# P V directly in front of the scores in a graph transformer block: both transposes behind them, V four batches ahead, u's power two steps late

## The chip, the cores and the metric

The kernel runs on one core of one Trainium2 chip. The metric is the device time of one execution in microseconds (us); the kernel before takes 465.31 us, the median of 3 runs (465.2 to 465.61).

## The reference, cut to what matters

64 batches of 128 nodes with 256 features pass through two layers, all in float32. `adj` (128x128) is shared by all batches.

```python
qkv = (x @ w_qkv).reshape(b, n, 3, 8, 32).transpose(2, 0, 3, 1, 4)
attn = einsum('bhnd,bhmd->bhnm', q, k) * 32 ** -0.5
attn = softmax(where(adj == 0, -inf, attn))
o = einsum('bhnm,bhmd->bhnd', attn, v).transpose(0, 2, 1, 3).reshape(b, n, 256)
o = o @ w_proj + b_proj
t = x + o + layernorm(o) * gamma + beta
x1 = layernorm(t)
u = x1 + einsum('nm,bmd->bnd', adj, x1) @ weight + bias
out = layernorm(u)
```

## The kernel before, in words

The kernel is one software pipeline written out by hand. Every engine has a program of its own that runs a loop over steps `t`, from `FIRST = -6` to `B + 5` (L123), and in a step each engine handles several batches of different age. There is one step for each batch; engines are strictly in order and meet through semaphores only, so the place of an operation in its engine's step is its priority.

TensorE's step (L459 to L558), in order: the second half of K or Q (`k_or_q(t, 1)`, into `kq_bank`); the projection of batch t-3 into `w_bank` (7 matmuls, L471 and L472); the four transposes of heads 2 and 3 of each half of batch t-2 into `v_bank` (L482); the scores of batch t (16 instructions, L491), four heads at a time, each in its own quarter of the array's rows (32 rows by 128 columns), into four banks `s_bank0` to `s_bank3`; the other four transposes of batch t-2 into `kq_bank` (L500); the adjacency product of batch t-4 (4 instructions, L509) into `oy_bank`; V of batch t+1 into `v_bank` (6 matmuls, L521); the first half of the next K or Q; P V of batch t-2 (16 instructions, L544), four heads at a time, each in its own quarter of the columns (128 rows by 32 columns), into `oy_bank`; the product with `w_gnn` of batch t-4 into `v_bank` (6 matmuls, L557). K and Q are made for two batches at once, K in even and Q in odd steps. A product of split operands (`product`, L444) is six matmuls of 256 columns each: high by high, high by low and low by high, for two halves of the contraction.

Each bank is emptied by ScalarE or VectorE before TensorE writes it again, and `v_bank` is written three times in a step (transposes, V, w_gnn), `kq_bank` and `oy_bank` twice.

ScalarE (L250 to L300) takes exponentials in pairs per head group (`exps(j, b)`, L241: one ACTIVATE and one accumulator read for each of 2 tiles), empties `kq_bank` and `v_bank`, makes the high parts of o and y, the factor `gain` = 1 + gamma * rstd (L290) and the output (L274). Of the exponentials of batch t only head group 3 is taken in step t; groups 0, 2 and 1 are taken at the start of step t+1.

VectorE (L369 to L436) adds the mask and takes the minimum (`mask_and_min`, L356: two tiles for each head group), inverts the sums, makes the low parts (L315), and does the statistics (`bn_stats`, `bn_aggr`) and the element-wise work of the normalisations. GpSimd (L186 to L227) divides the probabilities (L182, two operations of 128x512), splits x transposed into a high and a low part (L193, L197), adds beta (L227) and b_gnn (L219), and raises the variances to the power -0.5: o's in L210, and in L206 t's of batch t-4 together with u's of batch t-5. That one operation waits for both moments.

SyncE issues all transfers (L128 to L168). The input buffers `x_in` and `xt_in` hold 3 pairs of batches. The fill also holds the set-up of the weights: the columns of `w_proj`, `b_proj`, `w_gnn` and `b_gnn` are centred on VectorE in step 1 (`center_weights`, L330), the high parts of `w_qkv` are made on ScalarE ahead of the loop (L246 to L248), the low parts on VectorE ahead of the loop (L361 to L365).

Of the kernel before, what the change touches and what calls it, by code (L numbers as in the profile page):

```python
# [10 lines left out]
def gnn_block_kernel(nc, x, x_t, adj, adj_cols, w_qkv, w_proj, b_proj, gamma, beta, w_gnn, b_gnn, out):  # L11

    B, N, D = x.shape
# [8 lines left out]
    HUGE = 3e38  # L24

    ctx = ExitStack()
    with ctx:
# [28 lines left out]
        x_in = sb("x_in", [128, 3, 2, D])  # L56
        xt_in = sb("xt_in", [128, 3, KC, 2, N])
        xt_hi = sb("xt_hi", [128, 3, KC, 2, N], F32R)
        xt_lo = sb("xt_lo", [128, 3, KC, 2, N], F32R)
        q_t, k_t = sb("q_t", [128, 2, KC, 2, N]), sb("k_t", [128, 2, KC, 2, N])  # L60
        v_sb = sb("v_sb", [128, 6, D])
        xb = sb("xb", [128, 4, D])

        probs = sb("probs", [128, 2, HC, KC, N])
        neg_max, row_sum, row_inv = (sb(n, [128, 2, HC, KC]) for n in ("neg_max", "row_sum", "row_inv"))
        probs_t = sb("probs_t", [128, 2, HC, KC, N])
        o_t_hi, o_t_lo = sb("o_t_hi", [128, 2, KC, N], F32R), sb("o_t_lo", [128, 2, KC, N], F32R)
        gain = sb("gain", [128, 2, D])
        t_sb = sb("t_sb", [128, 2, D])
        x1, x1_bias = sb("x1", [128, 2, D]), sb("x1_bias", [128, 2, D])  # L70
        y_t_hi, y_t_lo = sb("y_t_hi", [128, 2, KC, N], F32R), sb("y_t_lo", [128, 2, KC, N], F32R)
        u_sb = sb("u_sb", [128, 3, D])
        out_sb = sb("out_sb", [128, 4, D])

        o_raw, t_raw, u_raw = (sb(n, [128, 2, 9]) for n in ("o_raw", "t_raw", "u_raw"))
# [7 lines left out]
        xt_loaded, x_loaded = ([sem(f"{n}{i}") for i in range(3)] for n in ("xt_loaded", "x_loaded"))  # L83
        out_stored = [sem(f"out_stored{n}") for n in range(4)]
# [18 lines left out]
        o_stats, o_moments, o_rstd_made, gain_made = sem("o_stats"), sem("o_moments"), sem("o_rstd_made"), sem("gain_made")  # L103
# [5 lines left out]
        def real(b):  # L109
            return 0 <= b < B  # L110
# [4 lines left out]

        def kq_real(t):
            return 0 <= pair_of(t) < PAIRS
# [5 lines left out]
        FIRST, LAST = -6, B + 6  # L123
# [3 lines left out]
        def _(sp):  # L127
            def load_xt(p):  # L128
                sp.dma_start(xt_in[:, p % 3], x_t[p]).then_inc(xt_loaded[p % 3], 16)

            def load_x(p):
                sp.dma_start(x_in[:, p % 3], x[2 * p:2 * p + 2].rearrange("b n d -> n b d")).then_inc(x_loaded[p % 3], 16)
# [11 lines left out]
            load_x(0)  # L144
            sp.dma_start(beta_b[:], beta.partition_broadcast(128)).then_inc(beta_in, 16)
            sp.dma_start(wproj[:], w_proj.rearrange("(c p) e -> p c e", p=128)).then_inc(wproj_in, 16)
            sp.wait_ge(bias_zero, 1)
            sp.dma_start(bias_rows[0:2, :], b_proj.partition_broadcast(2)).then_inc(bias_in, 16)
            sp.dma_start(gamma_b[:], gamma.partition_broadcast(128)).then_inc(gamma_in, 16)
            load_xt(2)  # L150
            load_x(1)
            sp.dma_start(wgnn[:], w_gnn.rearrange("(c p) e -> p c e", p=128)).then_inc(wgnn_in, 16)
            sp.dma_start(b_gnn_b[:], b_gnn.partition_broadcast(128)).then_inc(b_gnn_in, 16)
            sp.dma_start(adj_t[:], adj_cols).then_inc(adjt_in, 16)
            load_x(2)

            for t in range(FIRST, LAST):
                if t % 2 == 1 and 3 <= (t + 9) // 2 < PAIRS:
                    sp.wait_ge(xt_lo_made, (t + 9) // 2 - 2)
                    load_xt((t + 9) // 2)  # L160
                if t % 2 == 1 and 3 <= (t + 3) // 2 < PAIRS:
                    sp.wait_ge(x_added, 2 * ((t + 3) // 2 - 2))
                    load_x((t + 3) // 2)
                if real(t - 6):
                    sp.wait_ge(out_made, t - 5)
                    sp.dma_start(out[t - 6], out_sb[:, (t - 6) % 4]).then_inc(out_stored[(t - 6) % 4], 16)
            for n in range(4):
                sp.wait_ge(out_stored[n], 16 * (B // 4))  # L168

        @block.gpsimd  # L170
        def _(pool):
# [7 lines left out]
            def normalise(i, b):  # L179
                p = probs[:, b % 2, 2 * i:2 * i + 2]  # L180
                pool.wait_ge(inv_made[i], b + 1)
                nc.gpsimd.tensor_tensor(  # L182
                    p, p, row_inv[:, b % 2, 2 * i:2 * i + 2, :, None].to_broadcast([128, 2, KC, N]),
                    ALU.mult).then_inc(normed[i], 1)

            for t in range(FIRST, LAST):  # L186

                if t % 2 == 1 and 0 <= (t + 5) // 2 < PAIRS:
                    p = (t + 5) // 2
                    pool.wait_ge(xt_loaded[p % 3], 16 * (p // 3 + 1))  # L190
                    if p >= 3:
                        pool.wait_ge(v_done, 2 * p - 4)
                    nc.gpsimd.tensor_copy(xt_hi[:, p % 3], xt_in[:, p % 3]).then_inc(xt_hi_made, 1)  # L193
                if t % 2 == 0 and 0 <= (t + 4) // 2 < PAIRS:
                    p = (t + 4) // 2
                    pool.wait_ge(xt_hi_made, p + 1)
                    nc.gpsimd.tensor_tensor(xt_lo[:, p % 3], xt_in[:, p % 3], xt_hi[:, p % 3].bitcast(F32),  # L197
                                            ALU.subtract).then_inc(xt_lo_made, 1)
                if 0 <= t - 4 <= B:
                    if t - 4 == 0:  # L200
                        pool.wait_ge(pool_set, 1)
# [381 lines left out]
```

## Time and profile before

| what | value |
|---|---|
| median of 3 runs | 465.31 us |
| the profiled execution's own time | 465.82 us |
| span of the profiled execution | 464.0 us |
| busy, TensorE matmul | 440.7 us (95%) |
| busy, TensorE weight load | 395.2 us (85%) |
| busy, VectorE | 394.3 us (85%) |
| busy, ScalarE | 402.0 us (87%) |
| busy, GpSimd | 356.9 us (77%) |
| chain that ended last, share of TensorE | 87% |
| mean granted TensorE clock | 0.965 |

The span runs from the first to the last instruction, and the execution's own time is 1.82 us longer. Matmuls are pipelined and their ends are modelled, so that a matmul row overlaps the next; what counts is the distance from one start to the next.

### The profile page before, as it was taken

To read this page: it belongs to the slowest core of one execution; us is meant where nothing else is said; L and a number is where in the kernel's file an instruction comes from. 1 tells how busy PE (TensorE), PEld (TensorE's weight loads), DVE (VectorE), ACT (ScalarE), POOL (GpSimd) and SP (SyncE) were. 2 spreads that over 40 slices of the span, in tenths; PEclk is the share of its full clock that TensorE was granted. 3 is DMA by queue.
4 is the path that set the end of the run, shared out by engine and by line. 5 is a ranking of instruction groups with operands and counts; after the bars stand their busy time and mean duration, and the time that the engine had idled before them with its cause. 6 is when DMAs were issued, how large, how long until landed. Compare 5 with 4: busy or idle time off the path is not lost.

```text
span 464.0 us, 14945 instructions
## 1 busy us (share of the span) xinstructions
PE 440.7 (95%) x4824; PEld 395.2 (85%) x4824; DVE 394.3 (85%) x1957; ACT 402.0 (87%) x1542; POOL 356.9 (77%) x457
## 2 busy tenths in 40 slices
PE   7789999999999999999999999999999999999762
PEld 7678889989898989899989999898989898997651
DVE  2858989898899989998989898989999899989752
ACT  4478999999999999999999999999999999999631
POOL 4268878888888888888898888888888888767731
PEclk9859999999999999999999999999999999999975
DMA  7310121222212221221212212222122111100000
GB/s 252 112 48 23 59 72 51 66 71 66 60 41 67 69 70 49 70 70 58 57 50 70 69 52 67 69 65 62 40 69 69 47 47 47 49 14 24 23 25 23
DMA packets 24689, 27.97 MB, mean 60 GB/s; under 512 B 2210, under 2 KB 20516, under 8 KB 24612
## 3 DMA queue, kind: packets, MB, share of 16 engines
q1 hardware_dynamic: 24612, 27.01, 19.2%
q8 instruction: 40, 0.66, 0.6%
q14 instruction: 37, 0.30, 0.2%
HBM read 18.61 MB, written 8.39 MB: 58 GB/s over the span
## 4 chain that ended last, share of the span: by engine, by line
PE 87%; DVE 6%; issue 2%; ACT 2%; POOL 1%; DMA 1%; SPq 0%; POOLq 0%; DVEq 0%
PE v_bank L448 22%; PE kq_bank L448 19%; PE w_bank L448 9%; PE s_bank L491 9%; PE oy_bank L544 8%; PE kq_bank L500 8%; PE oy_bank L509 6%; PE v_bank L482 6%; PE w_bank L471 2%; DVE s_bank L356 1%; DMA wqkv<-in_L_gnn_w_qkv 1%; POOL tu_rstd L206 1%; ACT probs L241 1%; DVE u_sb L432 1%; DVE t_raw L373 1%
## 5 line engine op out<-in xcount | busy, mean ns | idle before, releaser
L241 ACT ACTIVATE probs<-s_bank,neg_max 128x128 f32<-128x128 f32 x512 | 181.1, 379 | 0.0
L356 DVE CUSTOM_DVE_ANT_0 s_bank<-s_bank,block_add 128x128 f32<-128x128 f32 x512 | 132.4, 320 | 5.8 <-PE s_bank L491 5.8
L182 POOL TENSOR_TENSOR probs<-probs,row_inv 128x512 f32<-128x512 f32 x128 | 130.5, 1041 | 7.2 <-DVE row_inv L397 7.1
L241 ACT ACTIVATION_READ_ACCUMULATOR probs<-s_bank,neg_max 128x1 f32 x512 | 112.8, 220 | 0.0
L206 POOL TENSOR_TENSOR tu_rstd<-tu_mv,minus_half 128x2 f32<-128x2 f32 x65 | 45.7, 703 | 83.7 <-DVE tu_mv L381 83.4
L356 DVE DVE_READ_ACCUMULATOR2_ANT neg_max<- 128x1 f32 x512 | 71.4, 139 | 0.0
L448 PE MATMUL kq_bank<-xt_hi,wqkv_hi 128*128 128x256 f32 x256 | 52.3, 286 | 0.9 <-DVE wqkv_lo L315 0.8
L448 PE MATMUL kq_bank<-xt_lo,wqkv_hi 128*128 128x256 f32 x256 | 52.2, 286 | 0.0
L278 ACT ACTIVATE probs_t<-kq_bank 128x512 f32<-128x512 f32 x64 | 38.3, 598 | 15.9 <-PE kq_bank L500 15.6
L448 PE MATMUL kq_bank<-xt_hi,wqkv_lo 128*128 128x256 f32 x256 | 51.7, 284 | 0.0
L491 PE MATMUL s_bank<-k_t,q_t 32*128 32x128 f32 x1024 | 49.3, 299 | 1.5 <-ACT probs L241 1.5
L227 POOL TENSOR_TENSOR xb<-x_in,beta_b 128x256 f32<-128x256 f32 x64 | 47.9, 748 | 0.0
L491 PEld LDWEIGHTS s_bank<-k_t,q_t 32*128 32x128 f32 x1024 | 36.4, 187 | 13.0 <-issue 10.5
L219 POOL TENSOR_TENSOR x_bias<-x,b_gnn_c 128x256 f32<-128x256 f32 x64 | 47.0, 735 | 0.5 <-DVE x L400 0.5
L509 PE MATMUL oy_bank<-adj_t,x 128*128 128x128 f32 x256 | 40.9, 283 | 5.6 <-DVE x L400 5.5
L544 PE MATMUL oy_bank<-probs_t,v_sb 128*32 128x128 f32 x1024 | 41.7, 281 | 4.3 <-DVE y_t_lo L315 4.3
L315 DVE TENSOR_TENSOR o_t_lo<-oy_bank,o_t_hi 128x256 fp32r<-128x256 f32 x64 | 27.1, 424 | 19.4 <-ACT o_t_hi L299 19.1
L274 ACT ACTIVATE out_sb<-u_sb,tu_rstd 128x256 f32<-128x256 f32 x64 | 32.4, 506 | 12.0 <-POOL tu_rstd L206 11.9
L500 PE MATMUL kq_bank<-ident,probs 128*128 128x128 f32 x256 | 42.5, 289 | 0.0
L482 PE MATMUL v_bank<-ident,probs 128*128 128x128 f32 x256 | 39.4, 277 | 2.6 <-POOL probs L182 2.6
L197 POOL TENSOR_TENSOR xt_lo<-xt_in,xt_hi 128x512 fp32r<-128x512 f32 x32 | 41.5, 1298 | 0.2
L448 PEld LDWEIGHTS kq_bank<-xt_hi,wqkv_hi 128*128 128x128 f32 x256 | 39.8, 191 | 2.0 <-issue 1.1
(88 smaller groups left out, 1197.2 us busy)
## 6 DMA issues: line engine op xcount, KB each, us to landing
xt_in<-in_x_cols SPq DMA_DIRECT2D x32, 256.0 KB, 2.7
x_in<-in_x SPq DMA_DIRECT2D x32, 256.0 KB, 2.9
result<-out_sb SPq DMA_DIRECT2D x64, 128.0 KB, 1.9
wqkv<-in_L_gnn_w_qkv SPq DMA_DIRECT2D x3, 256.0 KB, 4.3
wproj<-in_L_gnn_w_proj SPq DMA_DIRECT2D x1, 256.0 KB, 5.6
wgnn<-in_L_gnn_weight SPq DMA_DIRECT2D x1, 256.0 KB, 5.6
beta_b<-in_L_gnn_ln_beta SPq DMA_DIRECT2D x1, 128.0 KB, 5.4
gamma_b<-in_L_gnn_ln_gamma SPq DMA_DIRECT2D x1, 128.0 KB, 4.9
```

The costliest lines, as they stand in the source:

```text
L182: nc.gpsimd.tensor_tensor(p, p, row_inv[:, b % 2, 2 * i:2 * i + 2, :, None].to_broadcast([128, 2, KC, N]), ALU.mult).then_inc(normed[i], 1)
L206: nc.gpsimd.tensor_tensor(tu_rstd[:, (t - 4) % 3, :, 0], tu_mv[:, (t - 4) % 3, :, 1], minus_half[:], ALU.pow).then_inc(tu_rstd_made, 1)
L219: nc.gpsimd.tensor_tensor(x1_bias[:, t % 2], x1[:, t % 2], b_gnn_c[:], ALU.add).then_inc(x1_biased, 1)
L227: nc.gpsimd.tensor_tensor(xb[:, b % 4], x_in[:, b // 2 % 3, b % 2], beta_b[:], ALU.add).then_inc(x_added, 1)
L241: last = nc.scalar.activation(probs[:, b % 2, j, c], s_bank[j][:, c * N:c * N + N], ACT.Exp, bias=neg_max[:, b % 2, j, c:c + 1], scale=-1. ...
L356: last = nc.vector.tensor_tensor_reduce(out=s, in0=s, in1=block_add[:], scale=-SCALE, scalar=HUGE, op0=ALU.add, op1=ALU.min, accum_out=neg ...
L448: last = nc.tensor.matmul(dest, parts_l[i](c), parts_r[j](c), start=start and n == 0, stop=n == len(terms) - 1)
L482: last = nc.tensor.transpose(v_bank[:, i * N:i * N + N], probs[:, b % 2, 2 + i // 2, i % 2], ident[:])
L491: last = nc.tensor.matmul(s_bank[j][:, c * N:c * N + N], q_t[32 * j:32 * j + 32, p, c, b], k_t[32 * j:32 * j + 32, p, c, b], start=True, s ...
L500: last = nc.tensor.transpose(kq_bank[:, i * N:i * N + N], probs[:, b % 2, i // 2, i % 2], ident[:])
L509: last = nc.tensor.matmul(oy_bank[:, c * N:c * N + N], x1[:, b % 2, 128 * c:128 * c + 128], adj_t[:], start=True, stop=True)
L544: last = nc.tensor.matmul(oy_bank[32 * j:32 * j + 32, c * N:c * N + N], v_sb[:, b % 6, first:first + 32], probs_t[:, b % 2, j, c], start=T ...
```

## The change

It writes the same operations in another order on every engine and in another step. All buffers become deeper. TensorE's new step, with the waits left out:

```diff
-        FIRST, LAST = -6, B + 6
+        FIRST, LAST = -10, B + 10
+    LATE = 2
+    XR, PR, VR, BR, SR, OR = 4, 3, 8, 8, 4, 4
+        def values_in(t):
+            return [] if t < 0 else [b for b in (range(5) if t == 0 else (t + 4,)) if real(b)]
...
+                if real(t):
+                    scores_of(t)
...
+                    transpose_probs(1, v_bank, t - 2)
...
+                    transpose_probs(0, kq_bank, t - 2)
...
+                    project(t - 3)
...
+                    transform(t - 6)
...
+                    aggregate(t - 5)
...
+                    k_or_q(t + 1, 0)
+                for b in values_in(t):
...
+                    values_of(b)
+                if kq_real(t + 1):
+                    k_or_q(t + 1, 1).then_inc(kq_done, 1)
...
+                    attend(t - 2)
```

`transform` is the product with `w_gnn` (now of batch t-6), `aggregate` the adjacency product (t-5), `attend` is P V. Within the scores the head groups come as 1, 2, 3, 0 (3, 0, 1, 2 before). In step 0 `values_of` runs for batches 0 to 4, each after the one before has been copied out of `v_bank`.

The other engines' steps, in the order of their calls and without the waits:

```
ScalarE, step t:
    t == 0: weights_high_part(2, wv_in)
    t == 1: high_part(wproj_hi[:], wproj_c[:])
    t == 3: high_part(wgnn_hi[:], wgnn_c[:])
    o_high_part(t - 3), normalise_u(t - 7)
    evict_probs(1, v_bank, t - 2), evict_probs(0, kq_bank, t - 2)
    exps(2, t), exps(1, t), exps(3, t)
    y_high_part(t - 5), o_factor(t - 3), exps(0, t)
    evict_values(b) for b in values_in(t), evict_k_or_q(t + 1)
VectorE, step t:
    t == 0: weights_low_part(3, 2)
    add_x(t - 4), o_low_part(t - 3)
    mask_and_min(1, t), mask_and_min(2, t), mask_and_min(3, t)
    t_statistics(t - 4), o_statistics(t - 3), t_aggregate(t - 4), o_aggregate(t - 3)
    add_x1(t - 6), invert_sums(0, t - 1), u_statistics(t - 6)
    mask_and_min(0, t), u_aggregate(t - 6), y_low_part(t - 5), scale_o(t - 3)
    invert_sums(1, t), normalise_t(t - 4)
    t == 0: center_w_proj()
    t == 1: wproj_lo, center_biases()
    t == 2: center_w_gnn()
    t == 3: wgnn_lo
GpSimd, step t:
    normalise_probs(1, t - 1), bias_x1(t - 5), add_beta(t + 2), split_x_t(t + 2)
    o_power(t - 3), normalise_probs(0, t - 1), tu_power(t - 4)
```

All four exponentials of batch t are now taken in step t. `tu_power(b)` takes t's variance of batch b together with u's of batch b - 2 (b - 1 before), `normalise_u` therefore waits for the power of two batches later. The factor of o is made with an immediate bias:

```diff
-nc.scalar.activation(gain[:, b % 2], gamma_b[:], ACT.Identity, bias=ones_f[:, 0:1], scale=o_rstd[:, b % 2])
+nc.scalar.activation(o_mult[:, b % PR], gamma_b[:], ACT.Copy, bias=1.0, scale=o_rstd[:, b % SR])
```

SyncE's first transfers come in another order (the later ones keep their kind and size, issued as soon as the deeper buffers allow; the output of batch t-7 is stored in step t, t-6 before):

```diff
             load_xt(1)
-            load_x(0)
-            sp.dma_start(beta_b[:], ...)
             sp.dma_start(wproj[:], ...)
             sp.wait_ge(bias_zero, 1)
             sp.dma_start(bias_rows[0:2, :], ...)
+            load_x(0)
+            sp.dma_start(beta_b[:], ...)
             sp.dma_start(gamma_b[:], ...)
             load_xt(2)
-            load_x(1)
             sp.dma_start(wgnn[:], ...)
             sp.dma_start(b_gnn_b[:], ...)
             sp.dma_start(adj_t[:], ...)
+            load_x(1)
+            load_xt(3)
             load_x(2)
+            load_x(3)
```

## Rows read from the trace of the kernel before

**Rows 1.** Windows: us; busy of PE, PEld, DVE, ACT, POOL; granted clock, DMA share, GB/s.

```profile
18.90:32.60 13.70, 10.51 (x66) 8.73 (x65) 9.79 (x50) 6.52 (x27) 8.06 (x8) 0.50 0.15 39
40.97:428.29 387.32, 386.31 (x4402) 348.70 (x4401) 351.44 (x1771) 364.20 (x1416) 320.52 (x407) 1.00 0.19 58
428.29:464.00 35.71, 20.11 (x156) 16.57 (x155) 19.56 (x73) 14.09 (x42) 15.22 (x21) 0.74 0.07 23
```

**Rows 2.** Timeline of TensorE over one step: start, us, instructions merged by line.

```profile
205.17 0.60 PE L482 MATMUL v_bank<-ident,probs 128*128 128x128 f32 x4
205.70 0.73 PE L491 MATMUL s_bank<-k_t,q_t 32*128 32x128 f32 x16
206.36 0.66 PE L500 MATMUL kq_bank<-ident,probs 128*128 128x128 f32 x4
206.85 0.61 PE L509 MATMUL oy_bank<-adj_t,x 128*128 128x128 f32 x4
...
208.81 0.65 PE L544 MATMUL oy_bank<-probs_t,v_sb 128*32 128x128 f32 x16
209.39 0.50 PE L448 MATMUL v_bank<-wgnn_hi,y_t_hi 128*128 128x256 f32 x2
209.73 0.40 PE L448 MATMUL v_bank<-wgnn_lo,y_t_hi 128*128 128x256 f32 x2
209.96 0.40 PE L448 MATMUL v_bank<-wgnn_hi,y_t_lo 128*128 128x256 f32 x2
...
212.27 0.73 PE L491 MATMUL s_bank<-k_t,q_t 32*128 32x128 f32 x16
```

**Rows 3.** The same timeline in narrow windows, where parts of a group stand alone.

```profile
205.91 0.51 PE L491 MATMUL s_bank<-k_t,q_t 32*128 32x128 f32 x12
206.14 0.29 PE L491 MATMUL s_bank<-k_t,q_t 32*128 32x128 f32 x4
206.52 0.49 PE L500 MATMUL kq_bank<-ident,probs 128*128 128x128 f32 x3
208.61 0.28 PE L448 MATMUL kq_bank<-xt_hi,wqkv_lo 128*128 128x256 f32 x1
209.06 0.40 PE L544 MATMUL oy_bank<-probs_t,v_sb 128*32 128x128 f32 x8
212.07 0.27 PE L482 MATMUL v_bank<-ident,probs 128*128 128x128 f32 x1
```

**Rows 4.** Timeline of ScalarE in the same step.

```profile
204.61 0.39 ACT L241 ACTIVATE probs<-s_bank,neg_max 128x128 f32<-128x128 f32 x1
205.29 0.63 ACT L258 ACTIVATE q_t<-kq_bank 128x512 f32<-128x512 f32 x1
205.81 0.60 ACT L267 ACTIVATE probs_t<-v_bank 128x512 f32<-128x512 f32 x1
206.30 0.51 ACT L274 ACTIVATE out_sb<-u_sb,tu_rstd 128x256 f32<-128x256 f32 x1
```

**Rows 5.** Timeline of the fill, all engines.

```profile
5.62 0.36 SPq L149 DMA_DIRECT2D gamma_b<-in_L_gnn_ln_gamma  x1
...
8.94 1.29 POOL L197 TENSOR_TENSOR xt_lo<-xt_in,xt_hi 128x512 fp32r<-128x512 f32 x1
...
12.46 0.73 PE L491 MATMUL s_bank<-k_t,q_t 32*128 32x128 f32 x16
...
19.83 0.42 DVE L324 BATCH_NORM_STATS2 center_raw<-b_gnn_b 128x6 f32<-128x256 f32 x1
...
22.77 0.63 ACT L232 ACTIVATE wgnn_hi<-wgnn_c 128x512 fp32r<-128x512 f32 x1 [4.46 <-DVE wgnn_c L328]
```

**Rows 6.** DMA issues by line: count, KB each, median us to landing.

```profile
gamma_b<-in_L_gnn_ln_gamma SPq DMA_DIRECT2D x1, 128.0 KB, 4.9
```

**Rows 7.** Timeline of the drain, all engines.

```profile
448.91 1.14 PE L509 MATMUL oy_bank<-adj_t,x 128*128 128x128 f32 x4 [1.76 <-DVE x L400]
...
455.52 1.22 PE L509 MATMUL oy_bank<-adj_t,x 128*128 128x128 f32 x4 [2.89 <-DVE x L400]
```

More of the change, by code:

```diff
@@ L66, in gnn_block_kernel @@
[L66 to L75, printed above, removed]
@@ L220, in _ @@
[L220 to L227 removed]
+                    normalise_probs(0, t - 1)
+                if 0 <= t - 4 < B + LATE:
+                    tu_power(t - 4)
@@ new lines, in scores_of @@
+            def scores_of(b):
+                p = b // 2
+                pe.wait_ge(kq_made, kq_count(2 * p - 1))
+                for c in range(KC):
+                    for j in (1, 2, 3, 0):
+                        if c == 0 and b >= 1:
+                            pe.wait_ge(exp_done[j], b)
+                        last = nc.tensor.matmul(s_bank[j][:, c * N:c * N + N], q_t[32 * j:32 * j + 32, p % PR, c, b % 2],
+                                                k_t[32 * j:32 * j + 32, p % PR, c, b % 2], start=True, stop=True)
+                        if c == KC - 1:
+                            last.then_inc(s_done[j], 1)
@@ new lines, in transpose_probs, with attend @@
+            def transpose_probs(i, to_bank, b):
+                pe.wait_ge(normed[i], b + 1)
+                for n in range(4):
+                    last = nc.tensor.transpose(to_bank[:, n * N:n * N + N], probs[:, b % PR, 2 * i + n // 2, n % 2], ident[:])
+                last.then_inc(pt_done[i], 1)
+            def attend(b):
+                pe.wait_ge(pt_made[0], b + 1)
+                pe.wait_ge(pt_made[1], b + 1)
+                pe.wait_ge(v_made, b + 1)
+                for c in range(KC):
+                    for j in range(HC):
+                        first = 32 * (HC * c + j)
+                        last = nc.tensor.matmul(oy_bank[32 * j:32 * j + 32, c * N:c * N + N], v_sb[:, b % VR, first:first + 32],
+                                                probs_t[:, b % PR, j, c], start=True, stop=True)
+                last.then_inc(pv_done, 1)
@@ new lines, in aggregate, with transform @@
+            def aggregate(b):
+                if b == 0:
+                    pe.wait_ge(adjt_in, 16)
+                pe.wait_ge(x1_made, b + 1)
+                for c in range(KC):
+                    last = nc.tensor.matmul(oy_bank[:, c * N:c * N + N], x1[:, b % SR, 128 * c:128 * c + 128], adj_t[:],
+                                            start=True, stop=True)
+                last.then_inc(y_done, 1)
+            def transform(b):
+                if b == 0:
+                    pe.wait_ge(lo_made, 5)
+                pe.wait_ge(yt_lo_made, b + 1)
+                product(v_bank[:, 0:D], [lambda c, y=y: y[:, b % PR, c] for y in (y_t_hi, y_t_lo)],
+                        [lambda c, w=w: w[:, c] for w in (wgnn_hi, wgnn_lo)]).then_inc(w_done, 1)
```

555 lines of the change are left out of this document (290 added, 265 removed).

## The prediction, made before the changed kernel was run

> **What bounds the kernel now.** I read the windows first [rows 1]: from the scores of batch 4 at 40.97 us to those of batch 63 at 428.29 us, TensorE's matmuls are busy 386.3 of 387.3 us. No wait of note is left there, and the other engines have 23 to 67 us of room: ScalarE 364.2 us (6.17 us for each of the 59 steps), VectorE 351.4 us (5.96 us), GpSimd 320.5 us (5.43 us). One step takes 6.57 us, from the scores at 205.70 us to those at 212.27 us [rows 2]. So three parts have to be costed apart: the fill, 40.97 us up to the scores of batch 4; the steady part; and the drain, 35.71 us after the scores of batch 63 [rows 1].
>
> Then the timeline of TensorE within a step [rows 2, 3]. Full-array work keeps an even beat: two 256-column matmuls take 0.23 to 0.24 us from start to start (209.73 to 209.96), so 0.12 us each, and transposes come 0.11 us apart (206.52 to 206.85 for three). But each time the array goes from whole to quartered or back, two things happen. The next matmul starts late: 212.07 to 212.27 (0.20 us, beat 0.11), 206.14 to 206.36 (0.22 us for the wave of scores, beat 0.11 to 0.12), 208.61 to 208.81 (0.20, beat 0.12), and from the last but one wave of P V 209.06 to 209.39 (0.33, two beats would be 0.22). That is some 0.09 us each. And the second wave or matmul comes late, as its weights were not loaded ahead: 0.21 us for the scores (205.70 to 205.91) where the next two waves take 0.23 together; 0.34 us for the first pair of w_gnn (209.39 to 209.73) instead of 0.24; 0.16 us for the transposes (206.36 to 206.52) instead of 0.11; nearly nothing for P V. In sum, entering the scores costs 0.09 + 0.10 = 0.19 us, leaving P V for w_gnn 0.09 + 0.10 = 0.19 us, leaving the scores for transposes 0.09 + 0.05 = 0.14 us, entering P V about 0.11 us: 0.63 us of each step are changes of the array's shape.
>
> **The change, part by part.**
>
> *The order on TensorE.* The operations are the same. Before, scores and P V each stand between full-array work: four changes of shape. After, P V stands directly in front of the scores: whole to quarter columns, quarter columns to quarter rows, quarter rows to whole. The exit from P V into w_gnn (0.19 us) goes. The entry into the scores stays in doubt, as no row shows scores behind P V: at least nothing (the array never becomes whole between them, and a gain below nothing would need the scores faster than their own beat), at most the 0.19 us that the scores pay behind transposes [rows 2, 3]. I take 0.19 us, the row of the same instructions; their weights are still loaded to other parts of the array than P V's. The new neighbours whole to whole (transposes to projection, w_gnn to adjacency) I cost at nothing: transposes to adjacency show no gap above the beat (0.33 us for three, 206.52 to 206.85) [rows 2, 3]. So a step of TensorE takes 6.57 - 0.19 = 6.38 us, and between both ends 6.19 to 6.38 us.
>
> The Trainium skill, "TensorEngine Tiling (Array Packing)", Key Properties, says that a change of the tiling mode, not of the tile alone, drains TensorE. P V (128 x 32) and the scores (32 x 128) are two modes, so by that rule the drain between them stays and only one of four is saved; without it two would be, which is the second case below. The trace agrees for the four changes that it has.
>
> *ScalarE.* A step's work is the same but for o's factor, which loses its operand for the bias: 0.1 us at most, off the path. Pairs of exponentials come 0.34 us apart (0.68 us from 204.61 to 205.29 for two), the copies of 512 columns about 0.5 us [rows 4]. What is new is a ring: before, three of four head groups' exponentials ran a step late, now scores, masks and all four exponentials lie in one step. From the first scores, 0.66 us to the transposes behind them, about 0.7 us until the first copy can start (205.17 to 205.81, with 0.05 for the first transpose) [rows 2, 4], then 2 x 0.5 for the copies, 8 x 0.34 for the exponentials, 0.3 for y's high part and 0.4 to 0.5 for the factor, and from the last exponential about 0.1 to the last head group's scores, which overlaps 0.1 of the 0.66: 0.66 + 0.7 + 1.0 + 2.72 + 0.3 + 0.45 + 0.1 = 5.9 to 6.0 us. It is under 6.38 us, so TensorE still sets the step, but by 0.4 us only.
>
> *VectorE, GpSimd, the powers and deeper buffers.* The masks of head group 0 wait behind t's and o's statistics and u's addition; the exponentials of group 0 come last on ScalarE, and I get them ready about 0.1 us before they are asked for. The power of u two steps late takes u's statistics out of the path of t's power. Busy time stays below 6.0 us on VectorE and 5.5 us on GpSimd [rows 1], so I cost all of it at nothing in the steady part; were the cover gone, ScalarE's ring would show it. V four ahead and the deeper buffers add no instruction; transfers use 19% of the DMA engines there [rows 1], and all wait for older batches.
>
> *SyncE.* Same transfers. In the fill, x and beta move behind w_proj and the bias row. Beta now has ahead of it all that gamma has before but gamma itself, and gamma lands at 5.62 + 4.9 = 10.5 us [rows 5, 6]; I put beta at 10 us.
>
> **The fill gets longer.** On GpSimd `add_beta(0)` now stands ahead of the low part of pair 1, and waits for beta. The low part (1.29 us, over at 10.2 us before) ends at about 10 + 0.75 + 1.3 = 12.1 us, and K of pair 1, in front of the first scores, starts with it: the scores of batch 0 come at 13.8 us instead of 12.46 [rows 5], +1.3 us. The masks wait for V's weights (high part 0.63, low part 0.69 us, now behind K's copy): from 15.8 us. The exponentials of batch 0 end at 19.7 us. Only then ScalarE copies out the first V, and four more follow through the one bank, each its product (0.71 us, or 1.3 us at the 1.2 GHz that the trace shows from 18.9 to 32.6 us after thin work, [rows 1]), 0.35 us until the copy, 0.38 us for it and 0.1 us back: 1.5 to 2.1 us each. With the rest of Q the scores of batch 1 come at 26.4 to 29 us. Steps 1 to 3 then take 5 to 8 us each: exponentials no longer overlap the next step, centring stands in front of the masks of steps 2 and 3 (b_gnn and w_gnn took 2.9 us, 19.83 to 22.77, and I take nearly as much for b_proj), and ScalarE holds o's high part behind w_gnn's in step 3, for which it waited 4.46 us before [rows 5]. I come to 46 to 50 us for the scores of batch 4, and take 48: +7 us against 40.97. Part of that is work done ahead (four more V), which steps 60 to 63 lack.
>
> **Sum, against the profiled span.** 48.0, plus steps 4 and 5 without all their products, 2 x 6.05 = 12.1, plus 54 x 6.38 = 344.5, plus 0.6 for the few longer steps that the 387.3 us hold, plus steps 60 to 62 by ScalarE's ring, 3 x 6.0 = 18.0: the scores of batch 63 at 423.2 us (428.3 before). The drain: before, its steps took 6.6 us each (448.91 to 455.52, [rows 7]), a ring through u's statistics, the shared power, x1, adjacency and w_gnn. After, that ring is cut, and I count about 5.3 us a step, but the last batch has its adjacency one and w_gnn two steps later: 34.5 us against 35.7. The span is 457.7 us, 6.3 us less than 464.0. The profiled execution's own time would be 459.5 us; against the median of 465.31 us, which lies 0.5 us below the profiled one, I predict **459.0 us**.
>
> **The rivals.** *No drain between P V and the scores* (for it: the array stays quartered; against it: each of four changes seen costs the same 0.09 us). The step falls by up to 0.19 us more, to 6.19 us, just above ScalarE's ring: 54 x 0.19 = 10.3 us less, 449 us.
>
> *ScalarE's ring sets the step*, and the kernel is slower. The place is scores, first transposes, their copy, four pairs of exponentials, next scores. Each of its 12 hand-overs was taken at the best of the trace, and if group 0's masks come late by some tenths (VectorE has 0.1 us of slack there), the ring grows by that. It decides from 6.38 us, and the gain is gone at 6.38 + 6.3 / 54 = 6.50 us. At 6.55 us the kernel takes 459.0 + 54 x 0.17 = 468 us. Against it: ScalarE's busy 6.17 us a step has overlaps in it and still lies below.
>
> *The fill eats the gain.* If the five V and the centring run in the slower clock for longer, the scores of batch 4 come at 54 us: 459 + 6 = 465 us, no change. *The change doesn't do what it says* can be left out here: the order is fixed in the program.
>
> **How the numbers follow.** The forecast has 0.60, no drain 0.10, the ring 0.15, the long fill 0.15. A measurement can tell 0.2% from no change, 0.9 us: faster is under 464.4 us. The forecast's own range is 455 to 463 us (fill 45 to 50 us, step +-0.04 us). The range to 450 takes in part of the case without drain, to 466 the long fill and the ring's milder half. Faster: 0.60 + 0.10 and half of the long fill, 0.78; same 0.06; slower 0.16.
>
> **What would show it.** Right: matmuls of the last wave of P V and the first of the scores 0.20 us apart, 0.21 us to the second wave, w_gnn's first pair at 0.24 us behind the projection, steps of 6.38 us, scores of batch 1 after 26 us and of batch 4 at 46 to 50 us, TensorE without idle time from batch 6 on. Wrong: steps of 6.2 us (no drain), TensorE waiting for the exponentials or for the copy of probabilities in each step (the ring), or a fill under 44 or over 52 us.

## The result and the profile after

The kernel after takes **469.83 us** (median of 4 runs, 469.12 to 469.98), the one before 465.46 us beside it (465.2 to 465.97): a ratio of 1.0091, 95% interval 1.0079 to 1.0103. It is slower by 4.4 us, where 459.0 us and a gain of 6.3 us were forecast; it lies outside the range of 450 to 466 us, too. The profiled execution took 469.78 us, its span is 468.0 us (464.0 before).

The windows first, cut at the scores of batch 4 and of batch 63 as in [rows 1]. Columns: stretch, length, busy time of TensorE's matmuls and weight loads, VectorE, ScalarE, GpSimd, granted clock as a share of full speed, DMA share, GB/s. Kernel after:

```profile
30.70:47.80 17.10, 11.13 (x104) 9.14 (x104) 13.08 (x60) 10.29 (x42) 7.82 (x8) 1.00 0.11 33
47.80:52.49 4.69, 4.69 (x40) 4.35 (x38) 3.42 (x19) 4.05 (x19) 2.69 (x3) 0.64 0.00 0
52.49:432.68 380.19, 375.65 (x4372) 346.51 (x4368) 365.26 (x1761) 356.72 (x1408) 321.93 (x408) 1.00 0.19 56
432.68:468.00 35.32, 20.93 (x186) 18.06 (x182) 23.93 (x83) 15.10 (x45) 15.47 (x22) 0.85 0.09 31
```

Against [rows 1] the steady part is 387.32 - 380.19 = 7.13 us shorter and the drain 35.71 - 35.32 = 0.39 us, but the fill is 52.49 - 40.97 = 11.52 us longer: +4.0 us, the difference of the spans. Against the forecast (48.0, 375.2, 34.5) the fill is 4.5 us, the steady part 5.0 us and the drain 0.8 us too long. The steady step is 6.46 us, not 6.38.

Then the chain that ended last, which was 87% TensorE before, and the groups of VectorE's instructions. Kernel after:

```profile
DVE 44%; POOL 26%; issue 18%; PE 6%; ACT 3%; DMA 1%; SPq 1%; POOLq 0%; DVEq 0%
...
L455 DVE TENSOR_SCALAR x<-t_sb,tu_mv,tu_rstd 128x256 f32<-128x256 f32 x64 | 68.6, 1072 | 14.5 <-POOL tu_rstd L221 14.5
```

TensorE has left the chain; VectorE and GpSimd are in it. The 18% under "issue" are for the greater part pieces of 1.00 us, one in most steps, that stand where VectorE normalises t (at 251.96 us in the step shown below): time in which the engine waited for nothing that the profile names. VectorE's busy time rose from 394.3 to 414.0 us though it has the same instructions, and one group stands out: t's normalisation takes 1072 ns, where its neighbours of 256 columns take 0.41 to 0.43 us. It took 0.41 us before, ahead of the divisions and beside GpSimd's power of o. GpSimd's and VectorE's timelines, kernel before:

```profile
252.36 0.56 POOL L210 TENSOR_TENSOR o_rstd<-o_mv,minus_half 128x1 f32<-128x1 f32 x1
```

```profile
252.43 0.41 DVE L400 TENSOR_SCALAR x<-t_sb,tu_mv,tu_rstd 128x256 f32<-128x256 f32 x1
```

What stands beside it now, GpSimd's and VectorE's timeline around one of them, kernel after:

```profile
251.19 0.70 POOL L221 TENSOR_TENSOR tu_rstd<-tu_mv,minus_half 128x2 f32<-128x2 f32 x1
251.85 1.04 POOL L196 TENSOR_TENSOR probs<-probs,row_inv 128x512 f32<-128x512 f32 x1
253.13 0.73 POOL L235 TENSOR_TENSOR x_bias<-x,b_gnn_c 128x256 f32<-128x256 f32 x1 [0.23 <-DVE x L455]
...
256.14 0.55 POOL L228 TENSOR_TENSOR o_rstd<-o_mv,minus_half 128x1 f32<-128x1 f32 x1 [1.04 <-DVE o_mv L434]
256.66 1.04 POOL L196 TENSOR_TENSOR probs<-probs,row_inv 128x512 f32<-128x512 f32 x1
257.65 0.70 POOL L221 TENSOR_TENSOR tu_rstd<-tu_mv,minus_half 128x2 f32<-128x2 f32 x1
```

```profile
251.93 1.12 DVE L455 TENSOR_SCALAR x<-t_sb,tu_mv,tu_rstd 128x256 f32<-128x256 f32 x1 [0.21 <-POOL tu_rstd L221]
252.97 0.41 DVE L443 TENSOR_TENSOR t_sb<-w_bank,xb 128x256 f32<-128x256 f32 x1
253.30 0.41 DVE L365 TENSOR_TENSOR o_t_lo<-oy_bank,o_t_hi 128x256 fp32r<-128x256 f32 x1
253.63 0.28 DVE L410 CUSTOM_DVE_ANT_0 s_bank<-s_bank,block_add 128x128 f32<-128x128 f32 x1
...
255.87 0.20 DVE L434 BATCH_NORM_AGGREGATE o_mv<-o_raw 128x2 f32<-128x9 f32 x1
...
258.39 1.11 DVE L455 TENSOR_SCALAR x<-t_sb,tu_mv,tu_rstd 128x256 f32<-128x256 f32 x1 [0.22 <-POOL tu_rstd L221]
```

The reader is to see three things. GpSimd finishes the power at 251.89 us and goes on at once to a division of probabilities (`normalise_probs(1, t - 1)`, first in its step); the same power releases VectorE's normalisation, which starts 0.08 us behind the division and ends at 253.05, 0.16 us after it. Second, the rows close a ring: normalisation (251.93), t's sum, o's low part, six masks, statistics, o's moments (255.87), GpSimd's wait of 1.04 us for them, o's power (256.14), division (256.66), power (257.65), the next normalisation (258.39): 6.46 us, the step. Third, TensorE's projection waits for o's low part, now late by the stretch: its first matmul starts 0.41 us behind the second group of transposes (253.44 to 253.85, next rows), where 0.35 us are enough once the stretch is gone (255.63 to 255.98, the control of experiment 3).

The entry into the scores came out nearly as costed. TensorE's timeline, kernel after:

```profile
251.96 0.40 PE L585 MATMUL oy_bank<-probs_t,v_sb 128*32 128x128 f32 x8
252.29 0.73 PE L567 MATMUL s_bank<-k_t,q_t 32*128 32x128 f32 x16
252.95 0.66 PE L575 MATMUL v_bank<-ident,probs 128*128 128x128 f32 x4
253.44 0.60 PE L575 MATMUL kq_bank<-ident,probs 128*128 128x128 f32 x4
253.85 0.36 PE L595 MATMUL w_bank<-bias_parts,ones_r 128*128 128x256 f32 x1
```

The last wave of P V but one starts at 251.96 us and the first scores 0.33 us later, the distance that P V had to w_gnn in [rows 3]. In a narrower window the last wave stands at 252.07 us, 0.22 us ahead of the scores (0.20 written), and the second wave of scores 0.21 us behind the first.

The fill. Scores of batches 1 to 4 start at 29.13, 33.17, 41.38 and 52.49 us; step 3 alone takes 11.1 us. VectorE's, ScalarE's and GpSimd's timelines, kernel after:

```profile
35.66 0.70 DVE L389 CAST bias_hi<-bias_c 128x256 fp32r<-128x256 f32 x1
36.40 1.38 DVE L391 TENSOR_TENSOR bias_lo<-bias_c,bias_hi 128x256 f32<-128x256 f32 x1
...
42.78 0.70 DVE L378 TENSOR_SCALAR b_gnn_c<-b_gnn_b,center_mv 128x256 f32<-128x256 f32 x1
...
44.08 0.70 DVE L378 TENSOR_SCALAR wgnn_c<-wgnn,center_mv 128x256 f32<-128x256 f32 x1
...
45.36 0.35 DVE L378 TENSOR_SCALAR wgnn_c<-wgnn,center_mv 128x256 f32<-128x256 f32 x1
```

```profile
45.75 0.63 ACT L263 ACTIVATE wgnn_hi<-wgnn_c 128x512 fp32r<-128x512 f32 x1 [2.35 <-DVE wgnn_c L378]
46.28 0.37 ACT L294 ACTIVATE o_t_hi<-oy_bank 128x256 fp32r<-128x256 f32 x1
```

```profile
36.17 1.32 POOL L210 TENSOR_TENSOR xt_lo<-xt_in,xt_hi 128x512 fp32r<-128x512 f32 x1
...
42.30 1.04 POOL L196 TENSOR_TENSOR probs<-probs,row_inv 128x512 f32<-128x512 f32 x1 [0.95 <-DVE row_inv L418]
43.30 0.78 POOL L243 TENSOR_TENSOR xb<-x_in,beta_b 128x256 f32<-128x256 f32 x1
44.02 0.61 POOL L207 CAST xt_hi<-xt_in 128x512 fp32r<-128x512 f32 x1
```

The last centring, with GpSimd idle beside it, takes 0.35 us, the two before it 0.70 us, beside GpSimd's operations; the subtraction at 36.40 takes 1.38 us (0.42 before, at 18.57 us) and ends at 37.78, 0.29 us behind GpSimd's low part. ScalarE's high part of w_gnn waits 2.35 us for the centring and holds o's high part, and with it the projection.

### The profile page after: what moved, and what is told of

Same layout as the page of the kernel before. It is cut to its first block, busy times and chain, and to the rows that moved or that the text cites. A ratio compares the mean times of both kernels' runs of the same rounds, so it can differ in the third digit from the quotient of the medians.

```text
span 468.0 us, 14883 instructions
## 1 busy us (share of the span) xinstructions
PE 434.3 (93%) x4824; PEld 397.5 (85%) x4824; DVE 414.0 (88%) x1957; ACT 396.9 (85%) x1542; POOL 359.2 (77%) x458
## 4 chain that ended last, share of the span: by engine, by line
DVE 44%; POOL 26%; issue 18%; PE 6%; ACT 3%; DMA 1%; SPq 1%; POOLq 0%; DVEq 0%
DVE s_bank L410 15%; POOL probs L196 10%; POOL tu_rstd L221 10%; POOL o_rstd L228 7%; DVE t_sb L443 5%; DVE neg_max L410 5%; DVE o_t_lo L365 5%; DVE o_raw L430 4%; DVE t_raw L447 4%; PE v_bank L539 2%; ACT probs L272 2%; DVE o_mv L434 2%; DVE tu_mv L451 1%; DMA beta_b<-in_L_gnn_ln_beta 1%; PE kq_bank L539 1%
## 5 line engine op out<-in xcount | busy, mean ns | idle before, releaser
L272 ACT ACTIVATE probs<-s_bank,neg_max 128x128 f32<-128x128 f32 x512 | 183.2, 380 | 10.0 <-DVE neg_max L410 8.2
L196 POOL TENSOR_TENSOR probs<-probs,row_inv 128x512 f32<-128x512 f32 x128 | 134.1, 1048 | 17.2 <-DVE row_inv L418 17.1
L455 DVE TENSOR_SCALAR x<-t_sb,tu_mv,tu_rstd 128x256 f32<-128x256 f32 x64 | 68.6, 1072 | 14.5 <-POOL tu_rstd L221 14.5
L228 POOL TENSOR_TENSOR o_rstd<-o_mv,minus_half 128x1 f32<-128x1 f32 x64 | 35.0, 547 | 58.4 <-DVE o_mv L434 58.4
L410 DVE DVE_READ_ACCUMULATOR2_ANT neg_max<- 128x1 f32 x512 | 69.3, 135 | 0.0
L539 PE MATMUL kq_bank<-xt_hi,wqkv_hi 128*128 128x256 f32 x256 | 57.6, 306 | 3.0 <-POOL xt_lo L210 1.5
L289 ACT ACTIVATE probs_t<-v_bank 128x512 f32<-128x512 f32 x64 | 38.2, 597 | 21.5 <-PE v_bank L575 21.5
L575 PE MATMUL v_bank<-ident,probs 128*128 128x128 f32 x256 | 42.6, 289 | 0.0
L312 ACT ACTIVATE out_sb<-u_sb,tu_rstd 128x256 f32<-128x256 f32 x64 | 36.5, 570 | 6.1 <-POOL tu_rstd L221 6.1
L539 PEld LDWEIGHTS kq_bank<-xt_lo,wqkv_hi 128*128 128x128 f32 x256 | 40.2, 193 | 0.0
```

The lines of the kernel that those rows point to most:

```text
L196: nc.gpsimd.tensor_tensor(p, p, row_inv[:, b % SR, 2 * i:2 * i + 2, :, None].to_broadcast([128, 2, KC, N]), ALU.mult).then_inc(normed[i], 1)
L228: nc.gpsimd.tensor_tensor(o_rstd[:, b % SR], o_mv[:, b % SR, 1:2], minus_half[:, 0:1], ALU.pow).then_inc(o_rstd_made, 1)
L272: last = nc.scalar.activation(probs[:, b % PR, j, c], s_bank[j][:, c * N:c * N + N], ACT.Exp, bias=neg_max[:, b % SR, j, c:c + 1], scale=- ...
L410: last = nc.vector.tensor_tensor_reduce(out=s, in0=s, in1=block_add[:], scale=-SCALE, scalar=HUGE, op0=ALU.add, op1=ALU.min, accum_out=neg ...
L455: nc.vector.tensor_scalar(x1[:, b % SR], t_sb[:, b % SR], tu_mv[:, b % 8, 0, 0:1], tu_rstd[:, b % 8, 0], ALU.subtract, ALU.mult).then_inc( ...
L539: last = nc.tensor.matmul(dest, parts_l[i](c), parts_r[j](c), start=start and n == 0, stop=n == len(terms) - 1)
```

## The experiments

Theory A: VectorE and GpSimd shut each other out, and the new places of t's normalisation and of a division cost the steady part; separately, centring and five V make the fill long. Rivals: the order on TensorE costs more than thought, or ScalarE's ring sets the step. All ratios are against the kernel before, run beside.

**1. The bias first on GpSimd**, so that something that waits for x1 stands behind the power instead of a division.

```diff
-                if real(t - 1):
-                    normalise_probs(1, t - 1)
                 bias_x1(t - 5)
+                if real(t - 1):
+                    normalise_probs(1, t - 1)
```

> The changed kernel with one swap on GpSimd: b_gnn is added to x1 ahead of the division of the probabilities of heads 2 and 3, so that this division can no longer run beside t's normalisation on VectorE. Theory A (the steady step of 6.457 us is a ring VectorE-GpSimd: t's normalisation 1.07 us instead of 0.41 beside the division, x added, o's low part, masks, o's statistics, o's power, division, shared power): the normalisation takes 0.41 us again, TensorE's wait at the projection (0.06 us) goes, the step is 6.38 to 6.42 us and the kernel 2.5 to 4.5 us faster, 465.5 to 467.5 us. Theory B (TensorE's own order sets 6.457 us: full-array products behind transposes cost 0.06 us more than the beat): the normalisation gets short, the step stays at 6.45 us and the time at 469.5 to 470 us.

Measured 463.45 us, ratio 0.9962 (0.995 to 0.9974): 6.4 us under the kernel after. The group and the neighbourhood of one, kernel of experiment 1:

```profile
L455 DVE TENSOR_SCALAR x<-t_sb,tu_mv,tu_rstd 128x256 f32<-128x256 f32 x64 | 26.4, 413 | 2.7 <-POOL tu_rstd L221 2.5
```

```profile
254.74 0.70 POOL L221 TENSOR_TENSOR tu_rstd<-tu_mv,minus_half 128x2 f32<-128x2 f32 x1
255.97 0.73 POOL L235 TENSOR_TENSOR x_bias<-x,b_gnn_c 128x256 f32<-128x256 f32 x1 [0.53 <-DVE x L455]
256.65 1.05 POOL L196 TENSOR_TENSOR probs<-probs,row_inv 128x512 f32<-128x512 f32 x1
```

GpSimd now stands idle for 0.53 us while VectorE normalises; the instruction is back at 413 ns, the step at 6.387 us and TensorE at 81% of the chain. Theory A holds. The gain was larger than the 2.5 to 4.5 us that I wrote: the step fell by 0.07 us, and the last three steps, 6.04 to 6.46 us long in the kernel after, fell to 5.9.

**2. The collision put into the kernel before.** Its GpSimd takes the power of t and u, o's power and then both divisions; here the first division stands ahead of o's power:

```diff
                                             ALU.pow).then_inc(tu_rstd_made, 1)
+                if real(t - 1):
+                    normalise(1, t - 1)
                 if real(t - 3):
...
                 if real(t - 1):
-                    normalise(1, t - 1)
                     normalise(0, t - 1)
```

The expectation speaks of both divisions; the edit moves one, and o's power comes one division later, not 2 us.

> The kernel before, in which GpSimd's two 1.04 us divisions of the probabilities now stand between t's and u's power and o's power, so that they run beside VectorE's normalisation of t (0.41 us before). Theory A (VectorE and GpSimd shut each other out for the length of an instruction when VectorE's is of this kind): the normalisation takes 1.05 to 1.5 us instead of 0.41; the masks behind it come 0.6 to 1.1 us later, o's power 2 us later; the step, bound by TensorE here, rises from 6.57 by 0.0 to 0.4 us: 466 to 490 us. Theory B (the stretching after the change came of something else, such as the new place of the instruction): it stays at 0.41 to 0.45 us.

Measured 505.34 us, ratio 1.0857 (1.0839 to 1.0876). VectorE's group, and GpSimd's and VectorE's timeline, kernel of experiment 2:

```profile
L401 DVE TENSOR_SCALAR x<-t_sb,tu_mv,tu_rstd 128x256 f32<-128x256 f32 x64 | 69.3, 1083 | 10.1 <-POOL tu_rstd L206 3.6
```

```profile
250.76 1.04 POOL L182 TENSOR_TENSOR probs<-probs,row_inv 128x512 f32<-128x512 f32 x1
```

```profile
250.82 1.14 DVE L401 TENSOR_SCALAR x<-t_sb,tu_mv,tu_rstd 128x256 f32<-128x256 f32 x1
```

The instruction takes 1083 ns on average, and its end is again 0.16 us behind GpSimd's, with VectorE's program unchanged. So the new place in VectorE's program is not needed for the stretch. The step rose by 0.67 us (6.567 to 7.233), more than the 0.4 us that I allowed, and the time passed the 490 us of the expectation. I had taken TensorE's bound as a cover, but adjacency waits for x1 there. TensorE's wait, in all, times, longest (us), kernel of experiment 2:

```profile
PE oy_bank L510 <- DVE x L401: 31.9, 62, 2.9
```

How much of the 0.67 us comes of the stretch (1.08 - 0.41 = 0.67 us) and how much of o's later power was not separated.

The Trainium skill, "SBUF — State Buffer", Who interferes with whom, says that GpSimd's port pair is VectorE's second pair, and that a VectorE instruction in a 2-port mode, which a tensor-scalar or a cast can enter, and a GpSimd instruction exclude each other for the whole of the one issued first, the other being blocked fully. It says, too, that a VectorE instruction with two SBUF inputs contends with a GpSimd instruction that reads SBUF. The traces agree on which instructions grow beside GpSimd's large operations: tensor-scalar 0.41 to 1.07 us, cast 0.29 to 0.70, two SBUF inputs 0.42 to 1.38, while the low part that reads a bank (0.41 us at 253.30 above) is not stretched beside GpSimd's addition at 253.13. They differ in two things, and there the measurement decides: the blocked one is not held for its whole length (last section), and GpSimd's power of 128x1 did not hold the normalisation in the kernel before (0.41 us at 252.43, and none of the 64 took more than 415 ns).

**3. A whole-array transpose of the identity between P V and the scores, and, as a control, behind adjacency**, both on experiment 1, written to unused columns of `oy_bank`:

```diff
                                                 probs_t[:, b % PR, j, c], start=True, stop=True)
+                last = nc.tensor.transpose(oy_bank[:, 256:384], ident[:], ident[:])
                 last.then_inc(pv_done, 1)
```

The control has the same line at the end of `aggregate`. In both, the signal that the bank is written comes behind the transpose.

> The swap on GpSimd, and one transpose of the identity more in each step, into unused columns of oy_bank, directly behind P V and in front of the scores. Theory A (each change of the array's shape costs some 0.09 us and unloaded weights, the scores the same behind a product as behind P V): the transpose itself 0.11 us and one change more, 0.14 us: 0.25 us a step, 6.64 us, 16 us in all. Theory B (the scores directly behind P V were as dear as two changes): 0.11 us a step.

> The control for the kernel with the transpose between P V and the scores: the same transpose behind the adjacency product, amid whole-array work. It costs its beat of 0.11 us: 6.50 us a step, 7 us in all against the swap alone.

Measured 479.52 us, ratio 1.0299 (1.0281 to 1.0316), with steps of 6.647 us, and 469.95 us, ratio 1.0095 (1.0071 to 1.0119), with steps of 6.500 us. Both came out as expected. One matmul costs 0.113 us among its like and 0.260 us where it makes the array change its shape once more: the extra change costs 0.147 us. The later signal has no part in it, for the rows have the whole 0.26 us between P V and the scores: 0.83 us from start to start, and 0.58 us in the control. Kernel with the transpose between, then the control:

```profile
256.19 0.64 PE L585 MATMUL oy_bank<-probs_t,v_sb 128*32 128x128 f32 x16
256.76 0.33 PE L587 MATMUL oy_bank<-ident 128*128 128x128 f32 x1
257.02 0.73 PE L567 MATMUL s_bank<-k_t,q_t 32*128 32x128 f32 x16
```

```profile
253.90 0.65 PE L585 MATMUL oy_bank<-probs_t,v_sb 128*32 128x128 f32 x16
254.48 0.73 PE L567 MATMUL s_bank<-k_t,q_t 32*128 32x128 f32 x16
...
255.63 0.60 PE L575 MATMUL kq_bank<-ident,probs 128*128 128x128 f32 x4
255.98 0.37 PE L595 MATMUL w_bank<-bias_parts,ones_r 128*128 128x256 f32 x1
```

**4. P V taken away from the scores**, in front of the second half of K or Q (on experiment 1):

```diff
-                if kq_real(t + 1):
-                    k_or_q(t + 1, 1).then_inc(kq_done, 1)
                 if real(t - 2):
...
                     attend(t - 2)
+                if kq_real(t + 1):
+                    k_or_q(t + 1, 1).then_inc(kq_done, 1)
```

> As the first kernel of this set, and P V moved one place forward, in front of the second half of K or Q instead of directly in front of the scores: four changes of the array's shape in a step instead of three. Theory A (each way into whole-array products from P V costs 0.19 us and the scores cost the same behind a product as behind P V): TensorE's step grows by 0.19 to 0.20 us against the first kernel of this set, 11 to 12 us in all. Theory B (the gain of one change less is hidden under another ring): under 4 us.

Measured 496.93 us, ratio 1.0678 (1.0646 to 1.071), steps of 6.95 us: +0.56 us, of which a fourth shape change would be 0.19. The rest is for the greater part a wait, so this run could not settle the shape's price, and 3 was made for it. The group of P V with its waits, kernel of experiment 4:

```profile
L585 PE MATMUL oy_bank<-probs_t,v_sb 128*32 128x128 f32 x1024 | 41.7, 281 | 20.9 <-DVE y_t_lo L365 20.9
```

That is 0.34 us each time (20.9 us over 61 waits). The half of K or Q ahead of P V (0.7 us) covers the emptying of `oy_bank` by y's low part; P V put ahead of it waits there.

**5. The fill: V one batch ahead** (two V in step 0 instead of five), on the kernel after:

```diff
+    LEAD = 1
-            return [] if t < 0 else [b for b in (range(5) if t == 0 else (t + 4,)) if real(b)]
+            return [] if t < 0 else [b for b in (range(LEAD + 1) if t == 0 else (t + LEAD,)) if real(b)]
...
```

(TensorE's waits for V follow `LEAD` in the same way.)

> The changed kernel with V made one batch ahead instead of four: two V in step 0 instead of five. Theory A (the fill pays for the V by the piece, 2.12 us each from the copy of one to the copy of the next at 1.2 GHz): scores of batch 1 three times 2.12 = 6.4 us earlier, at 22.8 us instead of 29.1, the steady step unchanged at 6.46 us, the total 5 to 7 us shorter, 463 to 465 us, with the three V paid back in steps 60 to 62, where ScalarE or VectorE sets the pace. Theory B (the fill is bound by the centring on VectorE and by the clock, the V are only in its shadow): scores of batch 4 less than 2 us earlier, total within 2 us of 469.8.

Measured 463.48 us, ratio 0.9956 (0.9939 to 0.9973). Scores of batch 1 at 23.98 instead of 29.13 us and of batch 4 at 47.17 instead of 52.49; the first was expected at 22.8. The step stays at 6.46 us, so the four batches ahead brought nothing there that one does not bring. ScalarE's last copies of V in step 0, kernel after, show what a V costs:

```profile
25.83 0.39 ACT L285 ACTIVATE v_sb<-v_bank 128x256 f32<-128x256 f32 x1 [1.74 <-PE v_bank L539]
27.95 0.39 ACT L285 ACTIVATE v_sb<-v_bank 128x256 f32<-128x256 f32 x1 [1.74 <-PE v_bank L539]
```

They are 2.12 us apart, at a granted clock of 1.2 GHz from 20.5 to 30.7 us, the top of my 1.5 to 2.1.

**6. Centring later**: experiments 1 and 5 together, with b_gnn centred in step 3 and w_gnn in step 4 (both in step 2 before), and w_gnn's high and low parts made in step 5 (step 3 before).

> The swap on GpSimd, V one batch ahead, and the centring of b_gnn and w_gnn moved from step 2 to steps 3 and 4, w_gnn's high and low parts from step 3 to step 5, where VectorE has less to do. If the three causes add up: 469.8 - 3.5 - 6 - 3 = 457 us, under both kernels. If centring later only moves the delay, 460 us.

Measured 458.35 us, ratio 0.9844 (0.9808 to 0.988). The gains of experiments 1 and 5 (6.4 us each) would alone give 457.1 us, so no gain of the third edit is to be seen: the scores of batch 4 came at 42.76 us, but step 5 then took 10.55 us. The delay had only moved. The two edits without the third were not run.

**7. All centring at the end of VectorE's step 0**, while it waits for the V, on experiment 1, and the same with V one ahead:

```diff
                 if t == 0:
                     center_w_proj()
+                    center_biases()
+                    center_w_gnn()
...
```

(Both calls are gone from steps 1 and 2.)

> The swap on GpSimd, and all centring (w_proj, b_proj, b_gnn, w_gnn) at the end of VectorE's step 0, where it waits 8.4 us for the scores of batch 1. Theory A (in steps 2 and 3 the masks stand behind the centring, 4.1 and 3.6 us of VectorE's time, partly doubled by GpSimd beside it): scores of batch 1 at 29.1 to 29.5 us as before, steps 2 and 3 each 2.5 to 4 us shorter, scores of batch 4 at 46 to 48 us instead of 52.7, total 457 to 459 us. Theory B (the copies, the exponentials and the clock set these steps): under 2 us.

> As the kernel with all centring in step 0, and V one batch ahead. The scores of batch 1 come at 24 us, but the centring now ends at 27 us and holds their masks, so of the 5.2 us that V one ahead gave alone some 2 to 3 are left: scores of batch 4 at 43 to 45 us, total 454 to 456 us, under all others.

Measured 457.56 us, ratio 0.9821 (0.9782 to 0.9861), and 457.43 us, ratio 0.9821 (0.9797 to 0.9844). The first took 7.7 us off the fill in the profiled execution (batch 4 at 45.02 instead of 52.72 us), which was the fastest of its four; between the medians it gained 5.9 us. The second missed: the scores of batch 1 came 6 us earlier (22.91), but their masks stood behind the centring until 28.49 us (27 expected), TensorE waited 5.2 us for the exponentials behind them, and the scores of batch 4 came at 46.31. The clock of 1.2 GHz, granted from 18.9 to 29.1 us in the first, came from 29.8 to 40.0 us in the second. How much of the loss is the clock and how much the masks was not tried apart.

**8. The split of x_t ahead of the sum with beta on GpSimd**, on the first of 7, and the same with V two ahead (`LEAD = 2`):

```diff
+                split_x_t(t + 2)
                 if real(t + 2):
                     add_beta(t + 2)
-                split_x_t(t + 2)
```

> The kernel with the bias first and all centring in VectorE's step 0 (457.56 us), with GpSimd's split of x_t put ahead of its add of beta in each step. Theory A (the fill is a chain of late operands: the split of x_t for batch 2 stands behind the add of beta, so the V behind it comes late): the first steps begin up to 1.3 us earlier, the two additions of 0.6 to 0.7 us in front of the split; the steady step stays at 6.39 us; 456.0 to 457.6 us. Theory B (the first steps are set by the five V at the lower clock, whose copies come every 2.12 us): nothing, 457.6 us within its interval. Theory C (beta, now later by a split of 1.3 us, reaches the ring of the normalisation): the steady step rises by 0.1 us or more, 463 us or above.

> The same with V two steps ahead instead of four (three V in step 0 instead of five). Theory A (each V at the lower clock costs step 0 its 2.12 us, and is paid once): scores of batch 1 by about 25 us instead of 29.1, of batch 4 two to four us earlier, total 453 to 455 us. Theory B (as with V one ahead: the low-clock stretch returns later, at 29.8 to 40.0 us there, and takes the gain back): scores of batch 4 between 44 and 46 us, total 456.5 to 458 us. The steady step stays at 6.39 us in both.

Measured 456.16 us, ratio 0.9803 (0.9775 to 0.983), and 455.11 us, ratio 0.9778 (0.9753 to 0.9804), the **best kernel**, 10.5 us under the kernel before. Scores of batch 1 at 27.98 and 24.45 us, of batch 4 at 43.91 and 41.86, steps of 6.387 us in both. The first lies where theory A had it, the second 0.1 us above its range. The chain of the best kernel, and its steady part in the columns of [rows 1]:

```profile
PE 84%; DVE 6%; ACT 6%; issue 2%; POOL 1%; POOLq 0%; DVEq 0%
```

```profile
41.86:417.52 375.66, 373.23 (x4383) 345.63 (x4380) 339.83 (x1766) 351.98 (x1415) 321.85 (x407) 1.00 0.19 57
```

Against [rows 1] its fill is 41.86 - 40.97 = 0.89 us longer, its steady part 387.32 - 375.66 = 11.66 us shorter and its drain, 35.38 us, 0.33 us shorter. So the whole gain over the kernel before lies in the steady part, where the change was to bring it.

The intervals of 457.56, 456.16 and 455.11 us overlap, so the order among neighbours is likely, not shown.

**9. A control: centring behind the masks in the kernel before.**

```diff
-                if t == 1:
-                    center_weights()
...
                     mask_and_min(1, t)
+                if t == 1:
+                    center_weights()
```

> A control on the kernel before: its centring of the weights (15.31 to 22.7 us on VectorE) stands behind the masks of batch 1 instead of ahead of them. Theory A (in both kernels set-up work on VectorE ahead of masks lengthens the fill, whatever the order on TensorE): the second wave of scores of batch 1 no longer waits 0.91 us and the transposes of batch 0 no longer 2.58 us; the scores of batch 4 come 1 to 3.5 us earlier than 40.97 us, the steady step stays at 6.567 us; 462 to 464.6 us. Theory B (the fill of before is bound by TensorE's clock and the long way to the first x1, so the centring is hidden or comes back in step 2): within 0.7 us of 465.6 us. In either case what is left to the best kernel with the change, 455.1 us, is what the steady step brings.

Measured 470.27 us, ratio 1.0112 (1.0094 to 1.0129): slower, which neither theory had. Kernel of experiment 9, ScalarE's and TensorE's timelines:

```profile
28.18 0.63 ACT L232 ACTIVATE wgnn_hi<-wgnn_c 128x512 fp32r<-128x512 f32 x1 [4.83 <-DVE wgnn_c L328]
```

```profile
29.23 1.09 PE L482 MATMUL v_bank<-ident,probs 128*128 128x128 f32 x4 [8.05 <-ACT v_sb L294]
```

ScalarE's high part of w_gnn waits for the last centring, in front of a copy that TensorE waits for; centring 5.4 us later (the high part at 28.18 instead of 22.77) put the scores of batch 2 at 30.25 instead of 25.11. In this run it was not the masks that the centring held up, but ScalarE's queue. The run also says that the place of before was not waste; whether another place would serve the kernel before was not tried.

## Why the prediction was wrong

**The step that failed** is the one on VectorE and GpSimd: "Busy time stays below 6.0 us on VectorE and 5.5 us on GpSimd [rows 1], so I cost all of it at nothing in the steady part; were the cover gone, ScalarE's ring would show it." It compares the busy time of each engine alone and never asks which of their instructions would now run side by side. The first number failed with it: VectorE was busy for 365.26 us of the steady part, 6.19 us in each of the 59 steps (GpSimd 5.46). Putting t's normalisation last on VectorE, released by the power, and a division right behind the power on GpSimd makes them collide in every step. Undoing that alone (experiment 1) brought the part from the scores of batch 4 to those of batch 63 to 427.21 - 52.72 = 374.5 us, where 375.2 were forecast, and the step to 6.387 against 6.38. The collision was worth 6.4 us in the total, and with it goes the whole miss of the steady part. The kernel without it takes 463.45 us, within the range; what it lies above 459.0 us is in the fill, 52.72 us where 48 were taken.

**The fill was mis-sized.** I took 48 us out of 46 to 50 and the trace says 52.5; the rival with 54 us was nearer. The steps that I named were the right ones, but not their sizes: scores of batch 0 at 13.82 (13.8 written), of batch 1 at 29.13 (26.4 to 29), then steps 1 to 3 of 4.04, 8.21 and 11.11 us, 23.4 us together, where 5 to 8 each were written. What I left out is in the rows above: the centring instructions twice and thrice as long beside GpSimd, w_gnn's centring between the masks and o's high part, and a second stretch at 1.2 GHz from 47.8 to 51.2 us. In the profiled fills the centring's place was worth 7.7 us and the V ahead 5.3 us; the runs don't show how much of the 11.1 us each piece has.

**TensorE's order was right.** Three changes of shape remained, the entry into the scores behind P V costs nearly what it cost behind transposes (0.22 and 0.20 us, then 0.21 to the second wave), and 0.147 us for one more change (experiment 3) lies at the 0.14 us of the way out into transposes. With the collision gone the step is 6.387 us where 6.38 were costed; the rival without a drain needed 6.2 us and is refuted. The Trainium skill, "TensorEngine Tiling (Array Packing)", Key Properties, which says that a change of mode drains TensorE, has the trace with it: 0.22 us between P V and the scores, where the beat is 0.11 us.

**ScalarE's ring** did not set the step: with the collision gone the step is TensorE's. The rival that I gave 0.15 came near the measured time (468 us) by luck: it needed steps of 6.55 us, and the trace has 6.46 us and 4.5 us more of fill. A ring did decide, but through VectorE and GpSimd.

**The drain** took 35.3 us instead of 34.5; with experiment 1 it took 461.1 - 427.21 = 33.9.

**The chances.** Slower had 0.16. Faster rested on a sum of -6.3 us (fill +7.0, steady -12.1, drain -1.2), and two terms were off by 4.5 and 5.0 us in the same direction. The range took the fill's doubt in, but gave the step +-0.04 us with nothing for the pairs of engines.

## What to carry to other kernels

When a change moves work on VectorE and GpSimd, lay their new timelines side by side and look at pairs, not at busy times: an instruction that one semaphore releases on VectorE starts together with whatever GpSimd has next, so put there something that itself waits for VectorE. A work-ahead of n batches is paid once in the fill at the fill's own clock; weigh it against what the steps gain (here nothing: the step was the same with V one, two and four batches ahead). Set-up work belongs where its consumer on the next in-order queue does not hold others; moving it later only moved the hole in experiment 6 and cost 4.9 us in experiment 9.

## What the runs showed of the hardware that was not expected

The stretch goes both ways. In the fill of the kernel after, GpSimd's division (1.04 us) starts behind VectorE's low part with two SBUF inputs and takes 1.40 us:

```profile
33.92 0.66 DVE L365 TENSOR_TENSOR wproj_lo<-wproj_c,wproj_hi 128x512 fp32r<-128x512 f32 x1
```

```profile
34.08 1.40 POOL L196 TENSOR_TENSOR probs<-probs,row_inv 128x512 f32<-128x512 f32 x1 [0.95 <-DVE row_inv L418]
```

It ends at 35.48 where 35.12 was due. And VectorE's blocked instruction ends 0.16 us after GpSimd's (253.05 and 252.89; 251.96 and 251.80), less than its own 0.41 us: some of its length is not held up. Nor does each GpSimd operation stretch it: beside the power of 128x1 in the kernel before it kept its 0.41 us.
